# Row statistics of a middle phase made in the layer in front of it, with the second norm by algebra, two buffers for turned rows and one-hots in bf16

**Profile.** How to read it: one execution, slowest core, us unless ns; L and a number is a source line. 1 busy time by engine, 2 the same in 40 slices (tenths; PEclk the granted TensorE clock), 3 DMA queues, 4 the chain that set the end, 5 groups by cost and what they waited for, 6 DMA issues and landing times. The chain is left out here.

```text
span 2353.1 us, 29173 instructions
## 1 busy us (share of the span) xinstructions
PE 2051.2 (87%) x8892; PEld 1138.5 (48%) x8893; DVE 1334.6 (57%) x4082; ACT 780.0 (33%) x1391; POOL 399.3 (17%) x361
## 2 busy tenths in 40 slices
PE   6875789999999999975357999999589999999997
PEld 3453434454444444434334666666235565556556
DVE  3331455655646556456768888775255455555453
ACT  2210154444444545441121333333212223323322
POOL 1023000000000000142143111111213223222220
PEclk8665999999999999985578999999799999999998
DMA  4324423332323313127220111111200010101010
GB/s 146 116 76 154 128 78 103 82 116 62 109 85 96 119 59 104 48 61 289 70 62 29 40 45 45 47 47 43 78 14 23 23 41 19 36 27 37 18 36 27
DMA packets 106441, 167.12 MB, mean 71 GB/s; under 512 B 21225, under 2 KB 65359, under 8 KB 106200
## 3 DMA queue, kind: packets, MB, share of 16 engines
q1 hardware_dynamic: 87048, 114.56, 15.3%
q0 software_dynamic: 15056, 46.98, 6.5%
q10 hardware_dynamic: 4224, 4.19, 0.6%
HBM read 108.08 MB, written 57.16 MB: 70 GB/s over the span
## 5 line engine op out<-in xcount | busy, mean ns | idle before, releaser
L989 DVE TENSOR_REDUCE nm<-MX 128x2 f32<-128x1024 f32 x256 | 312.7, 1222 | 282.6 <-PE MX L871 282.1
L787 ACT ACTIVATE PT<-EX 128x512 f32<-128x512 f32 x512 | 277.6, 596 | 97.2 <-PE EX L859 94.7
L1631 PE MATMUL gp<-gate,xT 128*128 x568 | 264.0, 609 | 0.6 <-ACT xT L1581 0.6
L2109 DVE TENSOR_TENSOR pm<-S,wd 128x512 f32<-128x512 f32 (+3 forms) x256 | 113.6, 485 | 157.5 <-PE S L1976 157.2
L1631 PEld LDWEIGHTS gp<-gate,xT 128*128 128x128 f32 x568 | 105.9, 197 | 107.9 <-issue 107.9
L884 PE MATMUL AV<-PT,V 128*32 128x512 f32 x1024 | 140.1, 621 | 0.6 <-ACT OT L822 0.6
L859 PE MATMUL EX<-Qs,Ks 50*128 50x512 f32 x512 | 131.3, 510 | 9.1 <-ACT PT L787 4.6
L859 PEld LDWEIGHTS EX<-Qs,Ks 50*128 50x128 f32 x512 | 48.9, 188 | 184.1 <-issue 90.7
L1639 PE MATMUL yp<-lin,hidT 128*128 x568 | 134.5, 380 | 0.8 <-ACT hidT L1598 0.8
L919 PE MATMUL WB<-xeT,W 128*128 128x512 f32 x256 | 128.7, 636 | 5.1 <-DVEq L1012 4.3
L871 PE MATMUL MX<-Ks,Qs 48*128 48x512 f32 x512 | 116.9, 451 | 17.9 <-DVE nm L989 17.7
(11 more groups left out here) (369 smaller groups left out, 3427.0 us busy)
## 6 DMA issues: line engine op xcount, KB each, us to landing
W<-in_W POOLq DMA_DIRECT2D x16, 1024.0 KB, 7.6
scratch_parts<-parts SPq DMA_DIRECT2D x32, 512.0 KB, 3.8
Qs<-scratch_parts SPq DMA_DIRECT2D x192, 64.0 KB, 2.2
Ks<-scratch_parts SPq DMA_DIRECT2D x192, 64.0 KB, 2.2
scratch_ys<-ysb SPq DMA_DIRECT2D x71, 128.0 KB, 1.7
gate<-in_gate SPq DMA_DIRECT2D x16, 512.0 KB, 12.4
x_all<-in_x SPq DMA_DIRECT2D x8, 512.0 KB, 6.0
scratch_xnT<-xnTc SPq DMA_DIRECT2D x8, 512.0 KB, 5.8
```

The costliest lines, as they stand in the source:

```text
L787: A(PT[:, t % 2, 2 * p + e, :], EX[:, (4 * t + 2 * p + e) % 3, :], ACT.Exp).then_inc(e_done, 1)
L989: v.tensor_reduce(nm[:, g % 2, :, s], MX[:, :, :], AX.X, ALU.max, negate=True).then_inc(max_taken, 1)
L1631: mm = M(gp[:, g, :], xT[:, c, :], gate[:, c, ds(e, 1), g * HID:(g + 1) * HID].squeeze(1), start=(c == 0), stop=(c == C - 1))
L2109: V.tensor_tensor(pm[:, t % 2, e, 0:n], S[:, (2 * t + e) % 3, 0:n], weights(b, c), ALU.mult).then_inc(p_ready, 1)
```

**Old kernel.**

| | us |
|---|---|
| time, median of 3 runs (2350.45 to 2356.46) | 2353.51 |
| profiled execution: its own time | 2354.83 |
| profiled execution: span of the trace | 2353.1 |
| TensorE (PE) busy in the span | 2051.2 (87%) |
| VectorE (DVE) busy | 1334.6 (57%) |
| ScalarE (ACT) busy | 780.0 (33%) |
| GpSimd (POOL) busy | 399.3 (17%) |

**Computes.**

```python
x = x + L0_attn(xn, ...) + L0_ffn(xn, ...)          # layer 0
xn = (x - mean(x)) * rsqrt(var(x) + 1e-5)           # layer 1: no scale, no shift
# in L1_attn(xn):
xn1 = layernorm(xn, ln1_g, ln1_b)                   # eps 1e-5
pot = xn1 @ w_pot + b_pot
V, gamma = pot[..., 0], softplus(pot[..., 1]) + 0.1
# bk_core_diag(V, gamma), then a scan whose decay is exp(-gamma * 0.01), summed along the tokens
...
# in L1_ffn(xn):
var = mean(xn ** 2); r_in = xn * rsqrt(var + 1e-6) * rsqrt(256) * router_scale
probs = softmax(r_in @ router_w)                    # 8 experts, top 2
out = sum over the two chosen experts of combine * (gelu(xn @ gate0) * (xn @ gate1)) @ linear
x = x + L1_attn(xn, ...) + L1_ffn(xn, ...)
```

**Modification.** The mean and variance of the rows of x are made at the end of the attention phase of layer 0: for the first 24 tiles in three of the last steps of its loop, for four more in the last step, for the last four behind the last projection. The power of -1/2 is taken there as well, in two pieces, and small weights of the routing are loaded there. The second norm's statistics are no longer measured: the mean of y is taken as 0 and its variance as var / (var + 1e-5). The rows y are written straight to `y_all`. Turned rows and the logits' PSUM have two buffers each, TensorE turns batch b + 1 ahead of the logits of batch b, and the loops are written out. The prefix sum over tiles is accumulated in PSUM. The operands and results of the one-hot comparisons are bf16.

```diff
@@ -118,11 +118,18 @@
         sb("slot0", [P, NT], I32)
         sb("take0", [P, NT], I32)
         sb("pkeep0", [P, NT])
+        sb("x_moments", [P, NT, 2])
+        sb("x_var", [P, NT])
+        sb("x_rstd", [P, NT])
+        E1 = T["lin"].shape[0]
+        for name, shape in (("pv", [P, D // P, 3]), ("proj", [P, D // P, E1 + 2]), ("wpot", [P, D // P, 2]), ("psc", [P, E1]), ("bpot", [P, 2])):
+            sb(name, shape)
+        sem("routing_in")
         sem("dram_zeroed")
         sem("scattered0")
         phase_norm_route0(nc, T, G)
         phase_attention0_experts0(nc, T, G)
-        E1, HID = T["lin"].shape[0], T["lin"].shape[1]
+        HID = T["lin"].shape[1]
         sb("y_all", [P, NT, D])
         sb("dcol", [P, 2, NT])
...
@@ -750,6 +759,18 @@
                                 wait_filled(sp, place["f", b, 1])
                                 load(b + 2)
                             stack(4 * (b + 1) + n)
+                E = T["rw"].shape[1]
+                pv, proj, routing_in = G["pv"], G["proj"], G["routing_in"]
+                for c in range(C):
+                    part = slice(c * P, (c + 1) * P)
+                    sp.dma_start(pv[:, c, 0:1], column(T["rscale"][part])).then_inc(routing_in, 16)
+                    sp.dma_start(pv[:, c, 1:2], column(T["ln1_g"][part])).then_inc(routing_in, 16)
+                    sp.dma_start(pv[:, c, 2:3], column(T["ln1_b"][part])).then_inc(routing_in, 16)
+                    sp.dma_start(proj[:, c, 0:E], T["rw"][part, :]).then_inc(routing_in, 16)
+                sp.dma_start(G["wpot"][:, :, :], T["w_pot"].rearrange("(c p) n -> p c n", p=P)).then_inc(routing_in, 16)
+                sp.dma_start(G["psc"][:, :], row_of(T["pscale"], P)).then_inc(routing_in, 16)
+                sp.dma_start(G["bpot"][:, :], row_of(T["b_pot"], P)).then_inc(routing_in, 16)
+                sp.wait_ge(routing_in, 16 * (4 * C + 3))
 
             @block.gpsimd
             def _(pool):
@@ -774,6 +795,9 @@
                         out=back[t], out_offset=None, in_=T["ye"],
                         in_offset=bass.IndirectOffsetOnAxis(ap=take0[:, t:t + 1], axis=0),
                         bounds_check=B * N - 1, oob_is_err=False).then_inc(gathered[t * 4 // NT], 16)
+                for n, ts in enumerate((slice(0, NT - J), slice(NT - J, NT))):
+                    pool.wait_ge(x_var_ready, n + 1)
+                    nc.gpsimd.tensor_tensor(G["x_rstd"][:, ts], G["x_var"][:, ts], G["mhalf"][:, ts], ALU.pow).then_inc(x_rstd_ready, 1)
 
             @block.scalar
             def _(act):
@@ -1039,12 +1063,23 @@
                         st.link(v.tensor_scalar(gp, gp, 1.0, None, ALU.add))
                         v.reciprocal(gp, gp).then_inc(gates_open, 1)
 
-                def experts_in(g):
-                    ve.wait_ge(gathered[g], 16 * NT // 4)
-                    for t in range(g * NT // 4, (g + 1) * NT // 4):
+                def experts_in(first, end):
+                    ve.wait_ge(gathered[first * 4 // NT], 16 * NT // 4)
+                    for t in range(first, end):
                         la = v.scalar_tensor_tensor(out=x_all[:, t, :], in0=back[t], scalar=pkeep0[:, t:t + 1], in1=x_all[:, t, :],
                                                     op0=ALU.mult, op1=ALU.add)
-                    la.then_inc(moe_added, 1)
+                    st.link(la)
+
+                def moments(first, end):
+                    for t in range(first, end):
+                        la = v.bn_stats(stats[:, t - first, :], x_all[:, t, :])
+                    st.link(la)
+                    for t in range(first, end):
+                        la = v.bn_aggr(G["x_moments"][:, t, :], stats[:, t - first, :])
+                    st.link(la)
+
+                def variances(ts):
+                    v.tensor_scalar(G["x_var"][:, ts], G["x_moments"][:, ts, 1], 1e-5, None, ALU.add).then_inc(x_var_ready, 1)
 
                 v.memset(Ks[:, :, :, :].bitcast(F32), 1.0).then_inc(ones_ready, 1)
...
@@ -1072,12 +1107,21 @@
                     if b == B - 1 and u in (7, 9, 11):
                         if u == 7:
                             wait_freed(ve, place["w", b, 1])
-                        experts_in((u - 7) // 2)
+                        experts_in((u - 7) // 2 * 8, (u - 7) // 2 * 8 + 8)
+                    if b == B - 1 and u in (12, 13, 14):
+                        moments((u - 12) * 8, (u - 12) * 8 + 8)
+                    if b == B - 1 and u == NU - 1:
+                        experts_in(NT - 2 * J, NT - J)
+                        moments(NT - 2 * J, NT - J)
+                        variances(slice(0, NT - J))
                 for kind, n in (("o", 0), ("O", 0), ("O", 1), ("w", 0), ("w", 1)):
                     share(kind, B, n)
                 wait_freed(ve, place["w", B, 0])
                 wait_freed(ve, place["w", B, 1])
-                experts_in(3)
+                experts_in(NT - J, NT)
+                moments(NT - J, NT)
+                variances(slice(NT - J, NT))
+                ve.wait_ge(x_rstd_ready, 2)
         clear(nc, used)
 
...
@@ -1111,24 +1155,13 @@
         tile_no = sb("tile_no", [P, NS])
 
         spare = G["Wqkv"][:, :, :].rearrange("p c n -> p (c n)")
-        yT = spare[:, 0:C * N].rearrange("p (c n) -> p c n", n=N)
-        stats = sb("stats3", [P, J, 6])
-        stats2 = sb("stats32", [P, J, 6])
-        mvb = sb("mvb", [P, 2, J, 2])
-        vb = sb("vb", [P, J])
-        rb1 = sb("rstdx", [P, J])
-        mv = sb("mv3", [P, NT, 2])
-        msq = sb("msq", [P, J])
-        var2 = sb("var2", [P, 2, J])
+        yT = spare[:, 0:2 * C * N].rearrange("p (k c n) -> p k c n", k=2, n=N)
+        x_moments, x_rstd, pv, proj, wpot, psc, bpot = (G[n] for n in ("x_moments", "x_rstd", "pv", "proj", "wpot", "psc", "bpot"))
+        var2 = sb("var2", [P, 2, NT])
         rs = sb("rs", [P, 2, NT])
-        proj = sb("proj", [P, C, E + 2])
-        pv = sb("pv", [P, C, 4])
         lb = sb("lb", [P, C, P])
-        wpot = sb("wpot", [P, C, 2])
-        consts2 = sb("consts2", [P, 4])
-        psc = sb("psc", [P, E])
-        bpot = sb("bpot", [P, 2])
-        y = sb("y", [P, J, D])
+        consts2 = sb("consts2", [P, 2])
+        rows_area = sb("rows_area", [P, GR * P])
         lg = sb("lg3", [P, NT, E + 2])
         ra, rb, oh1, oh2, oh12 = (sb(n, [P, NT, E]) for n in ("ra1", "rb1", "oh1", "oh2", "oh12"))
         pot = sb("pot", [P, 3, NT])
@@ -1137,26 +1170,30 @@
         base = sb("base3", [P, 4, E])
         tcmp = sb("tcmp", [1, NS, E])
         turned = sb("turned", [3 * NT, 2, P])
-        row_no = sb("row_no", [P, P])
-        col_no = sb("col_no", [P, NS])
+        row_no = sb("row_no", [P, P], BF16)
+        col_no = sb("col_no", [P, NS], BF16)
         t_no = sb("t_no", [P, NT])
         p_no = sb("p_no", [P, 1])
         place_i = sb("place_i", [P, 2, NT], I32)
-        row_of_slot, tile_of_slot = sb("row_of_slot", [P, 2, NT]), sb("tile_of_slot", [P, 2, NT])
-        in_row = y[:, :, :].rearrange("p j d -> p (j d)").bitcast(BF16).rearrange("p (k g n) -> p k g n", k=2, n=P)
+        row_of_slot, tile_of_slot = sb("row_of_slot", [P, 2, NT]), sb("tile_of_slot", [P, 2, NT], BF16)
+        row_short = sb("row_short", [P, 2, NT], BF16)
+        in_row = rows_area[:, :].bitcast(BF16).rearrange("p (k g n) -> p k g n", k=2, n=P)
         ids = spare[:, 0:2 * GR * NS].bitcast(BF16).rearrange("p (k g h n) -> p k g h n", k=2, g=GR, h=2)
-        in_tile = spare[:, 2 * GR * NS:4 * GR * NS].rearrange("p (k g n) -> p k g n", k=2, n=NS)
+        in_tile = spare[:, 2 * GR * NS:3 * GR * NS].bitcast(BF16).rearrange("p (k g n) -> p k g n", k=2, n=NS)
         idp = sb("idp", [P, NS])
-        tp = ctx.enter_context(nc.psum_tensor("tp3", [P, C, N], F32))
-        lgp = ctx.enter_context(nc.psum_tensor("lgp3", [P, 512], F32))
...
@@ -1169,15 +1206,6 @@
         with nc.Block() as block:
             @block.sync
             def _(sp):
-                for c in range(C):
-                    part = slice(c * P, (c + 1) * P)
-                    sp.dma_start(pv[:, c, 0:1], column(T["rscale"][part])).then_inc(w_in, 16)
-                    sp.dma_start(pv[:, c, 1:2], column(T["ln1_g"][part])).then_inc(w_in, 16)
-                    sp.dma_start(pv[:, c, 2:3], column(T["ln1_b"][part])).then_inc(w_in, 16)
-                    sp.dma_start(proj[:, c, 0:E], T["rw"][part, :]).then_inc(w_in, 16)
-                sp.dma_start(wpot[:, :, :], T["w_pot"].rearrange("(c p) n -> p c n", p=P)).then_inc(w_in, 16)
-                sp.dma_start(psc[:, :], row_of(T["pscale"], P)).then_inc(w_in, 16)
-                sp.dma_start(bpot[:, :], row_of(T["b_pot"], P)).then_inc(w_in, 16)
                 sp.dma_start(T["x1"], x_all[:, :, :]).then_inc(x1_out, 16)
 
                 for e in range(E):
@@ -1185,9 +1213,9 @@
                         sp.dma_start(gate[:, c, e, :], T["gate"][e, c * P:(c + 1) * P].rearrange("p g h -> p (g h)")).then_inc(moe_w_in, 16)
```

(199 more changed lines are left out.)

**Outcome.** The kernel now needs 0.79% less time.

| | before | after |
|---|---|---|
| time, us, median of 5 runs each | 2353.51 (2349.51 to 2356.46) | 2337.03 (2330.97 to 2340.42) |
| ratio | | 0.9921, 95% interval 0.9898 to 0.9945 |
| profiled execution: own time / span | 2354.83 / 2353.1 | 2330.97 / 2329.2 |

The account below looks back on a forecast made before the run. VectorE and GpSimd were taken to bound the kernel where the change acts. 23.4 us up to the logits' end, about 10 us net included, plus about 1.5 us behind gave 25 us off 2353.5: 2328 us, range 2312 to 2336.

Parts of the forecast that it names:

- from the phase's first statistics to its first rows: Start of the middle phase: first normalized rows, 11.8 us after the first statistics before, start at once; about 10 us net.
- The loop: Middle phase's eight batches: TensorE becomes the bound, 8 x 5.56 = 44.5 us plus 1 us for constants; logits end near 1116.5.
- The clock: TensorE in the middle phase's loop: stays at 0.50 (1.2 GHz); rise to 2.4 GHz, near 2308 us, given 15%.
- The end of attention 0: Behind the last projection: about 2 us of statistics plus power added, half of 3.25 us expert additions removed; 1.5 us later.
- the unlikely slower side: Statistics before attention's last head groups delay VectorE, and waits on GpSimd's powers eat the rest: 2361 us; slower given 0.02.
- Behind the loop: After the middle phase's loop: shorter algebra and prefix sum take off about 1.5 us.
- One-hots in bf16: One-hot comparisons: zero gain, as one operand repeats each element and the 1.68 us calls look like waiting beside GpSimd.
- The weights: Expert weights stream for 43 us from the middle phase's start; the phase ends long after them, so no added wait.

**Why the prediction was right in its outcome and wrong in one step.**

**The outcome.** Forecast were 2328 us (2312 to 2336 gave the range) and faster. The ratio to the kernel before was 0.9921 (0.9898 to 0.9945), a gain of 18.6 us where 25 were forecast; that puts the kernel at 2334.9 us, inside the range, while the median of its five runs was 2337.03 us, 1 us above it. The direction and the mechanism of the loop held; the gain was smaller because one step, the end of attention 0, was mis-sized by 8.8 us. Luck hid part of that: the loop came out 3.4 us shorter than forecast, for a reason that the forecast did not have.

**Main cause of the gain.** The chain of statistics, power and rows from batch to batch is gone, and TensorE's work is dense. In the kernel before a batch took 7.4 us, of which TensorE had work for 5.56; after the change it takes 5.01, and the loop 43.6 us instead of 60.4. With a single buffer for turned rows, and no batch turned ahead, in the changed kernel the loop took 54.4 us and the kernel 2345.98 us (ratio 0.9956). So the second buffer, with the order of work that it allows, carries 10.8 us, and the chain taken off VectorE and GpSimd the other 6.0; the 6.0 are what is left over, as no run put the chain back. With the second statistics measured again batch by batch the loop took 45.5 us, and 5.01 us a batch from the second on: the algebra as such, which spares VectorE work, is worth no more than the 1.9 us at the start, once the first statistics and the powers are out of the loop.

Another 11.8 us, from the phase's first statistics to its first rows, fall away, and the forecast took them as won by moving the statistics. The trace of the kernel before says otherwise: the statistics and their power were done at 1071.95, 4.2 us after the start, but the constants stood ahead of the rows in VectorE's program. VectorE waited 5.74 us for the small routing weights, until 1075.78, and 1.96 us for TensorE's sums of them, until 1078.76; the rows started at 1079.53. In the changed kernel the weights are loaded a phase earlier and the rows stand ahead of the constants. By this reading about 7.6 of the 11.8 us hang on these two moves; no run takes them back by themselves.

**The loop (forecast: bound by TensorE, 8 x 5.56 us plus 1).** Right in kind, too long: 47 us were forecast from the first rows (1069.5 to 1116.5) and 43.6 measured. The terms give only 45.5 us, so 1.5 us of the 47 have no source. The rest is that 1.97 and 3.59 us were read off groups that stand behind pauses of 0.66 and 1.19 us; one behind the other their records overlap: the logits follow the transposes after 1.74 us (1099.68 to 1101.42) and the next transposes the logits after 3.27 (1096.41 to 1099.68), and a batch starts every 5.01 us.

**The clock (forecast: stays at 0.50 though TensorE is fully busy; 15% for a rise).** Right: from 1100 to 1110 us TensorE was busy 10.00 of 10 us at a granted clock of 0.50, 1.2 GHz. The Trainium skill, page TensorE: Matmul & The Clock Gate, section Part 4: PE-mode transpose, says that transposes do not bring the clock to its upper level, as they do not count as busy in the same way. The trace agrees with that, with the addition that products of only ten moving columns between them did not lift it either. No run here separates the two.

**The end of attention 0 (forecast: 1.5 us later).** This step failed. The forecast put about 2 us of statistics and power behind the last projection and took half of the expert additions away from there. From the last value products to the middle phase's first operation it took 25.4 us instead of 15.2, 10.3 more. Two things were missing from the sum, 5.8 and 2.6 us.

First, the statistics of the last steps stand in program order ahead of the last head group on VectorE. Its transposes were ready at 1051.1, VectorE took them up at 1054.26; TensorE was idle for 4.04 us instead of 0.90, and its granted clock fell from 1.00 to 0.50 for the projections behind (3.69 us became 5.73, the transposes' 1.07 became 1.89). With eight tiles' statistics one step earlier, where VectorE was waiting anyhow, this went back: 5.8 us. The forecast named the stall, but only as the unlikely slower side; the share of idle time on VectorE said nothing about where in its program order the work would stand, and the clock's part in it was not foreseen.

Second, the last four tiles' power made GpSimd the last engine to arrive at the end of the phase. Its drain there, the wait at a block's end for its own work, took 3.9 us from the issue of a power of 1.0 us and ended at 1072.1, 2.6 us after VectorE had arrived. In the kernel before GpSimd's drain had ended at 1038.1, some 27 us ahead of VectorE's. With that power moved to the start of the middle phase, 6.9 us from the last variance to the first rows became 3.3. The forecast charged the power's own time only.

With both put right the kernel took 2324.95 us (ratio 0.9888, 0.9869 to 0.9906), and this stretch 16.0 us. That is a gain of 26.4 us: the change as made had given back 9.5 us at the seam between the phases.

**Behind the loop (forecast: 1.5 us less).** 59.5 us became 57.9, 1.6 less: right. The prefix sum's extra products in PSUM lengthened VectorE's wait for them from 0.94 to 1.75 us, and the additions of 1.22 us and their copies went.

**One-hots in bf16 (forecast: nothing).** Right: the comparison over 128x568 took 1.68 us before and after, that over 128x1024 1.21 us before and after, and eight rounds started 2.73 us apart. The first comparison, with no GpSimd operation beside it, took 0.75 us in both kernels; the later ones start while GpSimd's operation of 2.05 us is under way. The Trainium skill, page Vector Engine (DVE) Microarchitecture Reference, section 5.1 Performance modes, tells that a two-source operation on 2-byte data ran at one element a cycle on trn2 when one of its operands read one element 16 times over. The trace agrees, the durations being the same to 0.01 us. The Trainium skill, page SBUF — State Buffer, section SBUF: two separate sides, calls the port pair that VectorE shares with GpSimd an exclusive lock, which the later starter waits for. The 0.75 and 1.68 us agree, though no run here took GpSimd's operation away.

**The weights (forecast: no wait).** Right: from the next phase's first VectorE operation to its first transposes it took 7.6 us before (1199.36 to 1206.96) and 7.4 after (1176.53 to 1183.89), and the products with the weights behind them waited for ScalarE's copy, not for a transfer. The transfers took longer than the forecast 43 us from the phase's start: they ran until about 1130, as the normalized rows are written out as well, which is still 43 us ahead of the phase's end.

**What to carry to other kernels.**

Work that moves from a bound stage into another stage's idle time is to be placed in the program order of the engine that runs it: the question is which wait it comes to stand in front of, and one step earlier or later can be worth more (5.8 us here) than the work itself (3.4 us for eight tiles' statistics). Look also at which engine arrives last at a seam between phases; an engine that was long done before the change may now hold it, with its drain. In a loop whose batches are a chain over several engines, look at both the chain and the buffers. With the chain cut and one buffer left, a batch still took 6.5 us instead of 5.0. The other half, two buffers with the chain left, was not run; VectorE's own turn of 7.4 us, which holds no wait for the turned rows, speaks against it. Work spared on an engine off the new bound was worth little (1.9 us, once). And in front of a loop, look at what stands in the program ahead of its first operation without being needed by it, as the constants did here.

**What the hardware showed that was not expected.**

- GpSimd's drain at the end of a block ended 2.9 us after the record of its last operation, a power over four columns (1069.27 to 1072.1 us), and 2.8 us after a power over 28 columns (1062.12 to 1064.9 us, with the last power moved away). In the kernel before, VectorE's drain ended within 0.1 us of its last operation's record (1064.8 us). The records of GpSimd's operations are rough, but not VectorE's wait: it reached the block's end at 1069.5 and was released at 1072.3.
- Behind the pause of 4.04 us before the transposes of the last head group the granted clock was 0.50 instead of 1.00, which cost TensorE 2.9 us on 24 instructions; with a pause of 0.90 us at the same place the clock stayed at 1.00.
- At 100% busy in the records, at a granted clock of 0.50, TensorE stayed at 1.2 GHz for the 41 us of the loop.
